# A recommendation tower: tail order, place of the bias, GpSimd's rests, and half a table multiplied in fp32

**Profiler page.** How to read it: one execution, slowest core, us unless ns; L and a number is a source line. 1 busy time by engine, 2 the same in 40 slices (tenths; PEclk the granted TensorE clock), 3 DMA queues, 4 the chain that set the end, 5 groups by cost and what they waited for, 6 DMA issues and landing times.

```text
span 108.5 us, 2414 instructions
## 1 busy us (share of the span) xinstructions
PE 101.3 (93%) x948; PEld 82.3 (76%) x948; DVE 75.6 (70%) x125; ACT 70.9 (65%) x138; POOL 68.3 (63%) x84
## 2 busy tenths in 40 slices
PE   4999999999999999999988999989989599899991
PEld 4597677686777867778858999958979399788960
DVE  2499999999999999999804389981585410369101
ACT  4299999999999998999924466770339002337210
POOL 3787877877778877777877787787878740000000
PEclk9999999999999999999999999999999999999999
DMA  2998957766747768599721212111212110000000
GB/s 40 366 261 257 352 202 125 261 125 243 236 169 293 191 244 248 171 319 409 267 53 50 56 50 54 48 48 48 53 50 54 48 48 0 0 6 0 0 0 1
DMA packets 6282, 14.78 MB, mean 136 GB/s; under 512 B 1840, under 2 KB 1973, under 8 KB 6272
## 3 DMA queue, kind: packets, MB, share of 16 engines
q1 hardware_dynamic: 4330, 10.68, 30.2%
q0 software_dynamic: 1920, 3.94, 12.9%
q10 hardware_dynamic: 22, 0.02, 0.1%
HBM read 14.64 MB, written 0.00 MB: 135 GB/s over the span
## 4 chain that ended last, share of the span: by engine, by line
POOL 58%; PE 19%; issue 16%; DMA 4%; ACT 1%; DVE 0%; DVEq 0%; POOLq 0%
POOL gath L380 44%; POOL table L380 10%; PE bank L735 5%; PE bank L720 5%; POOL rest L385 4%; PE gram L694 4%; DMA table<-in_tbl,idx 2%; DMA idx<-in_ids_cols 2%; PE bank L730 2%; PE bank L709 2%; PE bank L679 1%; DVE h2w L603 0%; PE bank L740 0%; ACT xT L526 0%; ACT y_rows L515 0%
## 5 line engine op out<-in xcount | busy, mean ns | idle before, releaser
L380 POOL DMA_INDIRECT gath<-in_tbl,idx x45 | 48.0, 1066 | 14.4 <-issue 10.1
L669 PE MATMUL bank<-onehot,parts 128*128 128x512 f32 x176 | 44.0, 403 | 0.0
L558 DVE TENSOR_TENSOR onehot<-gram,row 128x1536 fp32r<-128x1536 f32 x22 | 37.8, 1750 | 1.6 <-PE gram L652 1.6
L669 PEld LDWEIGHTS bank<-onehot,parts 128*128 128x128 f32 x176 | 32.9, 192 | 7.6 <-issue 0.7
L694 PEld LDWEIGHTS gram<-xT 128*64 128x64 f32 x512 | 15.3, 138 | 2.5 <-ACT xT L523 1.1
L694 PE MATMUL gram<-xT 128*64 128x54 f32 x512 | 16.0, 223 | 1.1 <-ACT xT L523 0.7
L380 POOL DMA_INDIRECT table<-in_tbl,idx x15 | 14.2, 948 | 4.4 <-issue 3.4
L483 ACT ACTIVATE onehot<-distance 128x512 fp32r<-128x512 f32 x22 | 13.9, 632 | 0.7
L550 DVE TENSOR_TENSOR parts<-table,parts 128x1024 fp32r<-128x1024 f32 (+1 forms) x12 | 13.5, 1127 | 0.0
L466 ACT CAST parts<-table 128x1024 fp32r<-128x1024 f32 (+1 forms) x12 | 11.6, 971 | 2.5 <-DMA table<-in_tbl 2.1
L479 ACT ACTIVATE distance<-ids_bc,minus_row 128x512 f32<-128x512 int32 x18 | 12.9, 715 | 0.0
(11 more groups left out here) (45 smaller groups left out, 78.7 us busy)
## 6 DMA issues: line engine op xcount, KB each, us to landing
table<-in_tbl SPq DMA_DIRECT2D x11, 512.0 KB, 5.2
ids_bc<-in_ids_rows SPq DMA_DIRECT2D x9, 256.0 KB, 4.6
wp<-in_w_pairs SPq DMA_DIRECT2D x1, 768.0 KB, 7.0
gath<-in_tbl,idx POOLq DMA_INDIRECT x45, 4.3
w_sb<-in_w SPq DMA_DIRECT2D x1, 512.0 KB, 7.6
dense_qj<-in_dense_qj SPq DMA_DIRECT2D x1, 256.0 KB, 7.0
denseT<-in_dense_t SPq DMA_DIRECT2D x1, 256.0 KB, 5.2
wd<-in_w_dense_a SPq DMA_DIRECT2D x1, 256.0 KB, 4.8
```

The costliest lines, as they stand in the source:

```text
L380: nc.gpsimd.indirect_dma_start(gathered(t, s), None, tables[GATHERED[s]], bass.IndirectOffsetOnAxis(idx[:, t * TABLES + GATHERED[s]:t * TA ...
L558: nc.vector.tensor_tensor(onehot[:, i % 2, c, :], bcast_bank(i, "vector").unsqueeze(1).broadcast_to([P, len(chunks), BATCH]), row[:, c].un ...
L669: last = nc.tensor.matmul(dst, parts[:, i % 2, part, c * DIM:(c + 1) * DIM], onehot[:, i % 2, c, :], start=(c == 0 and part == 0), stop=(c ...
```

**Starting point.**

- runs: 110.31, 111.91, 111.96 us (median 111.91)
- profiled execution: 110.3 us, span 108.5 us
- TensorE busy: 101.3 us (93%)
- VectorE, ScalarE, GpSimd busy: 75.6, 70.9, 68.3 us
- one-hot products (L669): 176, 44.0 us busy, 0.25 us each
- indirect DMAs (L380): 60, about 1.0 us each on GpSimd
- chain that ended last: GpSimd 58%, TensorE 19%, issue 16%
- granted TensorE clock: 0.99 to 1.00 in every stretch

**Task.**

```python
e = stack([tbl_k[ids[:, k]] for k in range(26)], axis=1)      # 512 x 26 x 128, fp32
c = concatenate([dense[:, None, :], e], axis=1)               # 27 features
inter = einsum('bfd,bgd->bfg', c, c)[:, iu, ju]               # 351 pairs, upper triangle
z = concatenate([dense, inter, dense], axis=1)                # 607
h = maximum(z @ W_top1 + b_top1, 0)                           # 512
h = maximum(h @ W_top2 + b_top2, 0)                           # 256
y = h @ W_top3                                                # 1
```

**Modification.** Table 0's first half (4 of 8 chunks of rows) is no longer split: its fp32 columns are multiplied as loaded with the one-hot, and only the second half is cast and split. The spread ids of ScalarE and VectorE have a semaphore each. The filler transposes ahead of the one-hot products go from 10 to 3. GpSimd's rests are kept in tiles 0 and 1 only. Two more groups are transposed behind the last one-hot table, and the steps of the tail come in another order. Layer 2's bias is added on VectorE in tiles 0 to 2; in tile 3 it stays a product on TensorE, but ahead of the last gathered group. The last two groups and the late layer 1 use the Gram banks.

```diff
-GROUP_BEHIND = {1: 1, 3: 1, 5: 1, 7: 1, 8: 1, 9: 1}
+GROUP_BEHIND = {1: 1, 3: 1, 5: 1, 7: 1, 8: 1, 9: 1, NOH - 1: 2}
-FILL = 10
+FILL = 3
+RESTING_TILES = 2
+BIAS_BY_TENSOR = (LATE_TILE,)
+def direct_chunks(i):
+    return CHUNKS // HALVES if i == 0 else 0
...
-    steps = [("bcast", 0), ("bcast", 1), ("fill",), ("cast", 0, 0), ("mark", 0, 0), ("low", 0, 0), ("cast", 0, 1), ("mark", 0, 1), ("low", 0, 1)]
-    steps += [("cast", 1, 0), ("mark", 1, 0), ("low", 1, 0), ("mark", 1, 1)]
+    steps = [("bcast", 0), ("bcast", 1), ("fill",), ("mark", 0, 0), ("cast", 0), ("mark", 0, 1), ("low", 0)]
+    steps += [("cast", 1), ("mark", 1, 0), ("low", 1), ("mark", 1, 1)]
...
-    steps += gram(0, 0) + take(1) + gram(0, 1) + take(1) + gram(0, 2) + gram(0, 3) + [("sum",)]
-    steps += moves(0) + grams(1)
-    steps += moves(1) + layer1(0) + take(4) + [("layer2", 0)] + grams(2)
-    steps += take(2) + moves(2) + layer1(1) + take(1) + [("layer2", 1)] + layer1(2) + take(1)
-    steps += [("group_rest", *steps[-1][1:])] + grams(3) + moves(3)
-    return steps + [("layer2", 2)] + last_layer1(3) + [("layer2", 3), ("turn",)]
+    steps += grams(0) + [("sum",)] + moves(0) + grams(1) + take(2) + layer1(0) + take(2) + moves(1)
+    steps += [("layer2", 0)] + grams(2) + moves(2) + layer1(1) + take(1) + [("layer2", 1)] + take(1) + layer1(2)
+    steps += take(1) + [("bias", 3)] + take(1)
+    steps += [("group_rest", *steps[-1][1:])] + grams(3) + moves(3) + [("layer2", 2)] + heads(3)
+    return steps + products(3) + [("layer2", 3), ("turn",)]
...
+        if early_group(s) or late_group(s):
+            bank_of[s] = ("unit", 2 * EARLY_REGION + (s[1] * len(GROUPS) + s[2]) % 2)
+        elif late_layer1(s):
+            bank_of[s] = ("unit", s[2])
...
                 if i >= 3:
-                    sp.wait_ge(parts_ready, cast_number(i - 2, 0))
+                    sp.wait_ge(parts_ready, i - 2)
+                    if direct_chunks(i - 3):
+                        sp.wait_ge(direct_done, 1)
...
-                    nc.gpsimd.memset(rest[:], 0.0).then_inc(rested, 1)
-                    pool.wait_ge(rested, len(GROUPS) * t + g + 1)
+                    if t < RESTING_TILES:
+                        nc.gpsimd.memset(rest[:], 0.0).then_inc(rested, 1)
+                        pool.wait_ge(rested, len(GROUPS) * t + g + 1)
...
+                    before_relu = bank_at(s)[:, 0:H2]
+                    if t not in BIAS_BY_TENSOR:
+                        before_relu = h2[:]
+                        nc.vector.tensor_tensor(h2[:], bank_at(s)[:, 0:H2], b2_bc[:], ALU.add).then_inc(biased, 1)
+                        dve.wait_ge(biased, t + 1)
...
                     for engine in ("vector", "scalar") if i < SCALAR_SPREADS else ("vector",):
-                        last = nc.tensor.matmul(bcast_bank(i, engine), pick[:, i:i + 1].broadcast_to([NOH, P]),
-                                                ids_r[:], start=True, stop=True)
-                    last.then_inc(bcast_full, 1)
+                        nc.tensor.matmul(bcast_bank(i, engine), pick[:, i:i + 1].broadcast_to([NOH, P]),
+                                         ids_r[:], start=True, stop=True).then_inc(bcast_full[engine], 1)
...
+                        if c < direct_chunks(i):
+                            if c == 0:
+                                pe.wait_ge(table_loaded[i], 16)
+                            last = nc.tensor.matmul(dst, table[:, i % 3, c * DIM:(c + 1) * DIM],
+                                                    onehot[:, i % 2, c, :].bitcast(F32), start=(c == 0), stop=False)
+                            if c == direct_chunks(i) - 1:
+                                last.then_inc(direct_done, 1)
+                            continue
+                        if c == direct_chunks(i):
+                            pe.wait_ge(parts_ready, i + 1)
...
+                elif s[0] == "bias":
+                    pe.wait_ge(b2_loaded, 16)
+                    pe.wait_ge(ones_ready, 1)
+                    for engine in evicted_by(FREED_WITH[("layer2", s[1])]):
+                        wait_evicted(engine, FREED_WITH[("layer2", s[1])])
+                    nc.tensor.matmul(bank_at(("layer2", s[1]))[:, 0:H2], ones[:], b2_bc[0:1, :], start=True, stop=False)
...
-                    nc.tensor.matmul(dst[:, 0:H2], ones[:], b2_row[:], start=True, stop=False)
...
-                                                    start=False, stop=(c == H1 // P - 1))
+                                                    start=(c == 0 and t not in BIAS_BY_TENSOR),
+                                                    stop=(c == H1 // P - 1))
```

More of the change, by code:

```diff
@@ L130, in plan_steps @@
         if n < NOH:
-            steps.append(("cast", n, 0))
+            steps.append(("cast", n))
         steps.append(("onehot", i))
@@ L137, in plan_steps @@
         if n < NOH:
-            steps += [("bcast", n), ("mark", n, 0), ("low", n, 0), ("mark", n, 1)]
+            steps += [("bcast", n), ("mark", n, 0), ("low", n), ("mark", n, 1)]
         if i == 0:
@@ L141, in plan_steps @@
         steps += take(GROUP_BEHIND.get(i, 0))
-    def gram(t, u):
-        return [("gram", t, u)]
     def grams(t):
@@ L153, in layer1, with heads, products @@
         return [step for part in range(len(PARTS_OF_H1[t])) for step in (("head", t, part), ("layer1", t, part))]
-    def last_layer1(t):
-        parts = range(len(PARTS_OF_H1[t]))
-        return [("head", t, part) for part in parts] + [("layer1", t, part) for part in parts]
-    steps += gram(0, 0) + take(1) + gram(0, 1) + take(1) + gram(0, 2) + gram(0, 3) + [("sum",)]
-    steps += moves(0) + grams(1)
-    steps += moves(1) + layer1(0) + take(4) + [("layer2", 0)] + grams(2)
-    steps += take(2) + moves(2) + layer1(1) + take(1) + [("layer2", 1)] + layer1(2) + take(1)
-    steps += [("group_rest", *steps[-1][1:])] + grams(3) + moves(3)
-    return steps + [("layer2", 2)] + last_layer1(3) + [("layer2", 3), ("turn",)]
+    def heads(t):
+        return [("head", t, part) for part in range(len(PARTS_OF_H1[t]))]
+    def products(t):
+        return [("layer1", t, part) for part in range(len(PARTS_OF_H1[t]))]
+    steps += grams(0) + [("sum",)] + moves(0) + grams(1) + take(2) + layer1(0) + take(2) + moves(1)
[3 more added lines that the diff above has]
+    return steps + products(3) + [("layer2", 3), ("turn",)]
 STEPS = plan_steps()
@@ L196, in early_group, with late_group, late_layer1, first_touches @@
     return s[0] == "group" and s[1] * len(GROUPS) + s[2] < EARLY_GROUPS
+def late_group(s):
+    return s[0] == "group" and s[1] == LATE_TILE and s[2] >= len(GROUPS) - 2
+def late_layer1(s):
+    return s[0] == "layer1" and s[1] == LATE_TILE
+def first_touches():
+    touched = [("layer1" if s[0] == "head" else "layer2", *s[1:]) if s[0] in ("head", "bias") else s for s in STEPS]
+    return list(dict.fromkeys(s for s in touched if s in USE))
 def plan_banks():
     bank_of, ring = {}, 0
-    for s in USES:
-        if early_group(s):
-            bank_of[s] = ("early", (s[1] * len(GROUPS) + s[2]) % 2)
+    for s in first_touches():
+        if early_group(s) or late_group(s):
+            bank_of[s] = ("unit", 2 * EARLY_REGION + (s[1] * len(GROUPS) + s[2]) % 2)
+        elif late_layer1(s):
+            bank_of[s] = ("unit", s[2])
         else:
@@ L208, in plan_banks @@
     emptied_by, holder = {}, {}
-    for s in USES:
+    for s in first_touches():
+        if late_group(s) or late_layer1(s):
+            continue
         if bank_of[s] in holder:
@@ L257, in build @@
         w2_sb = sb("w2_sb", [P, H1 // P, H2])
-        b2_row = sb("b2_row", [1, H2])
+        b2_bc = sb("b2_bc", [P, H2])
         ones = sb("ones", [1, P])
@@ L261, in build @@
         h1T = sb("h1T", [P, 2, H1 // P, P])
+        h2 = sb("h2", [P, H2])
         h2w = sb("h2w", [P, H2])
@@ L272, in build @@
         pick_ready = sem("pick_ready")
-        bcast_full = sem("bcast_full")
+        bcast_full = {"scalar": sem("bcast_full_for_scalar"), "vector": sem("bcast_full_for_vector")}
         ids_bc_loaded = [sem(f"ids_bc_loaded{i}") for i in range(NOH)]
@@ L296, in build @@
         parts_ready = sem("parts_ready")
+        direct_done = sem("direct_done")
         bank_full = sem("bank_full")
@@ L304, in build @@
         ones_ready = sem("ones_ready")
+        biased = sem("biased")
         y_turned = sem("y_turned")
@@ L320, in bank_at @@
                 return bank[n // 2][:, n % 2, :]
-            return gram[EARLY_REGION][:, n, :]
+            return gram[n // 2][:, n % 2, :]
         @block.sync
@@ L354, in _ @@
             sp.dma_start(w2_sb[:], w2).then_inc(w2_loaded, 16)
-            sp.dma_start(b2_row[:], b2).then_inc(b2_loaded, 16)
+            sp.dma_start(b2_bc[:], b2.broadcast_to([P, H2])).then_inc(b2_loaded, 16)
             sp.dma_start(w3_bc[:], w3.broadcast_to([P, H2])).then_inc(w3_loaded, 16)
@@ L375, in _ @@
                 if t == LATE_TILE:
```

(54 more changed lines are left out.)

**Forecast.** TensorE, busy for 93% of the span, was taken as the limit almost everywhere. Gains of 0.2, 2.6, 0.6 and 0.6 sum to 4.0 us: span 108.5 to 104.5, time 106.3; with some scatter allowed, 106.6 us, range 105.0 to 109.0.

**Effect.** Faster: a run takes 4.0% less time than it did.

The kernel takes 105.78 us after the change (median of ten runs, 105.31 to 106.68) against 110.30 before (ten runs on the same chip, 110.16 to 111.96). The ratio is 0.960, with a 95% interval of 0.956 to 0.964: 4.5 us less. The profiled execution took 105.74 us, with a span of 103.9 us against 108.5.

A forecast was written before the change was run, and what follows sets the result against it.

The forecast's parts named there:

- Waits in the middle: TensorE between the one-hot products and tile 3's Gram products: waits for evictions and gathered rows shrink, 2.6 us gained.
- The danger that the prediction named: GpSimd's 30 gathers without rests slow by some 0.3 us each, last rows 7 us later, about 113 us; slower 0.04.
- Bias products: TensorE's queue: two vanish and one moves before tile 3's Gram products, 0.6 us; behind them one of two counts, 0.6.
- tile 2's gain would be lost: Behind tile 3's Gram products: layer 1 would wait for ScalarE's moves of the pairs, ending at 100.07, so one gain is lost.
- Table 0: First one-hot products: start about 5.9 instead of 7.26, four fp32 products cost 1.9 us more, end near 11.8; 0.2 gained.
- the prediction's 0.96 us a product: Table 0's fp32 half: a product of 512 columns takes 0.96 us, against 0.50 for the split pair.

**Why the prediction was right, and where it was wrong.**

The main cause of the 4.5 us is what the prediction named: TensorE, the engine that sets the pace, lost waits and bias products from its queue. Between the end of table 0's one-hot products and the last product it needs 88.63 us instead of 94.24: 4.79 us less ahead of tile 3's Gram products, where 3.2 were forecast, and 0.82 less from there on, where 0.6 were forecast. Of this the order of steps makes 2.1 us, the waits for gathered rows 2.0 and the bias products 1.5; the front takes 1.0 back.

- **Waits in the middle, forecast at 2.6 us.** Right in kind, the largest part, and priced too low. TensorE waited 0.68 and 0.46 us for evictions and 0.48 and 1.12 us for gathered rows; all 2.74 us are gone. With the old order put back up to tile 3's Gram products, the kernel took 108.68 us instead of 105.78, and TensorE needed 2.12 us more between those two points: 1.1 of eviction waits, and about 1.0 in the stretches around them, where groups of transposes stand between other products. One of these evictions is ScalarE's, of layer 1's result of tile 0: with the old order it starts at 72.29 us, behind 2.23 us of moves of tile 1's pairs, with the new one at 68.83, ahead of them. The row waits too were worth more than their idle time of 1.6 us: in the kernel with the old order, which has none, the two stretches that held them are 1.96 us shorter than before. The prediction counted idle time alone.
- **The rests as part of why the rows come in time.** Perhaps more than needed. With the old order, and rests in the first two tiles only, there was no wait for rows; with the new order and rests in all tiles there was none in the profiled execution either, and TensorE needed the same 88.63 us. So either alone removed the 1.6 us for rows in these executions. But in both, table 0 was done later than before the change, by 1.61 and 1.26 us, which gave the gathers time, and in the second the last rows landed an estimated 0.3 us ahead of their use; that either would do without that delay is not shown. Both together do: with table 0 split again, done at 11.79 us, no wait for rows came back. The median with all the rests was 106.53 against 105.78, with overlapping intervals; whether rests cost anything in other executions is not settled. The danger that the prediction named, gathers that slow down without rests, did not come: those of the last tile took 0.951 us each on GpSimd, against 0.948 before, and the last was issued at 83.71 us instead of 86.65.
- **Bias products, forecast at 0.6 ahead of tile 3's Gram products and 0.6 behind.** Right in mechanism. Put back on TensorE in tiles 0 to 2, they made the kernel 107.35 us; tiles 0 and 1 cost 0.82 and 0.68 us, and tile 2 nothing. The forecast that tile 2's gain would be lost is seen directly: without that product the layer-1 products of tile 3 wait 0.56 us for ScalarE's moves, and with it they do not wait.
- **Table 0, forecast as a gain of 0.2 us.** Wrong: a loss of 1.03 us. The start was as forecast (5.97 us), the duration was not: the sum had 3.84 us for four fp32 products and they took 5.1 (from 5.97 to 13.02 less the 1.93 us of the eight split passes behind them). The sum did not come out by its own terms either: a start 1.3 us earlier and 1.9 us more of work are a loss of about 0.5 us. It gave a gain because it priced all of table 0 at full speed, and table 0 had not run so before: it took 4.73 us, from 7.26 to 11.99, against 3.85 for the next table (12.42 to 16.27). With table 0 split as before and ten filler transposes, the kernel took 104.76 us, 1.0 less.

The reason for that last miss lies in when the products run. The granted clock of the page is 1.00 from the start, but the instructions do not run at one speed. Here are stretches of the fp32 instructions alone, in the changed kernel and then in one that also multiplies the first half of the sixth one-hot table in fp32, in the middle of the loop (stretch, its length, TensorE's busy time with the instructions that started or ran in it, weight loads, granted clock, DMA share, GB/s):

```profile
7.50:9.20 1.70, 1.70 (x3) 0.67 (x2) 1.00 1.01 404
9.20:11.10 1.90, 1.90 (x5) 0.57 (x3) 1.00 0.37 128
```

```profile
9.20:11.10 1.90, 1.90 (x3) 0.67 (x2) 1.00 0.39 135
...
32.30:36.20 3.90, 3.70 (x8) 1.44 (x8) 1.00 0.49 132
```

And single instructions of the changed kernel, from narrow windows of TensorE's timeline:

```profile
6.96 1.92 PE L693 MATMUL bank<-onehot,table 128*128 128x512 f32 x2
...
7.81 1.72 PE L693 MATMUL bank<-onehot,table 128*128 128x512 f32 x2
...
8.66 1.30 PE L693 MATMUL bank<-onehot,table 128*128 128x512 f32 x2
...
9.80 1.45 PE L693 MATMUL bank<-onehot,table 128*128 128x512 f32 x3
```

The starts are 0.85 us apart (6.96, 7.81, 8.66) until about 9.2 us, and 0.43 apart from about 9.4 (9.80, then 10.23 and 10.66 in later windows): one to two, the ratio of TensorE's two levels of 1.2 and 2.4 GHz. TensorE had been at work without a break since 1.52 us, with transposes and the spreads of the ids. The Trainium skill, "TensorE: Matmul & The Clock Gate", Part 1, gives 426.7 and 215.7 ns from start to start for 512 columns at these two levels; twice that is 0.85 and 0.43, so the trace agrees, if an instruction here is two passes. The Trainium skill, "FP8 and Floating Point Precision", section "TensorE Precision Notes", gives true fp32 four passes, which is two such instructions a product; the trace agrees with that as well, with eight instructions for four products. The first of these pages also warns, under "Seeing it yourself", against fully trusting the clock events of traces; here the granted clock and the spacing differ, and the spacing decides.

So a full-speed fp32 half costs 8 x 0.43 = 3.4 us against 1.93 for the split passes, which the kernel with a second such half confirmed (1.6 us more for that table, 107.63 us in all); the prediction's 0.96 us a product was even a little high for that. What it lacked is the slow stretch: the half at the very start pays about 1.7 us more (5.1 less 3.4), because nearly four of its eight instructions ran in the slow stretch. The earlier start by 1.29 us bought mostly half-speed time. Delaying the start to 7.40 with ten filler transposes instead of three shortened the same eight by 0.74 us. What raises the clock at that moment stays open. The DMA traffic, which falls from 404 to 128 GB/s between the two stretches of the changed kernel, does not do it alone: in the other kernel it is as low, 135 GB/s, from 9.20 to 11.10, and the instructions there still start 0.85 us apart (8.66, 9.51, 10.37).

Added up behind table 0: 2.1 us for the order, 1.5 for the bias and 2.0 for the rows make the 5.6 us; less 1.0 at the front, the 4.6 that separate the last products. The forecast total of 4.0 us came this near to 4.6 in part by luck: it was 1.2 us too high at the front (a gain of 0.2 where 1.0 was lost) and 1.6 too low ahead of tile 3's Gram products, and the two errors nearly cancelled.

**What to carry to other kernels.**

When one engine is busy for over 90%, read its queue as a list of lengths and waits: a product that another engine can do in passing is worth its full length, unless a wait right behind it takes the gain, and a wait is worth only what no other wait would replace, but not only its idle time: compare the whole stretch from start to start. Work that starts earlier in a kernel's first microseconds may run at half speed there; cost it by rows of that stretch, not by rows from the middle. Two remedies for one wait do not add up: undo each alone to see whether either would have done, and look at whether something else, such as a later front, made room meanwhile.

**What the hardware showed that was not expected.**

- TensorE ran its first one-hot products at half speed until about 9.2 us, though it had worked since 1.52 us and the granted clock shows 1.00 throughout.
- That moment moves between executions: in the kernel with a second fp32 half, the stretch from 9.20 to 11.10 holds only three fp32 instructions against five, and table 0's eight took 5.70 us from their first start to that of the next kind instead of 4.72. The other three profiles of kernels that start them at 5.97 us have 4.62, 4.94 and 5.29. This may be part of why the changed kernel's runs scatter by 1.4 us; single unprofiled runs can't show it.
- GpSimd's last gather was issued at 86.65 us before and at 85.42 in the kernel with the new order and all the rests, although both have sixteen rests. The gathers of the first three tiles took 1066 ns each on average before and 1042 there, which over 45 of them makes 1.1 us; no run shows whether the new order is the reason.
